# Three-layer attention kernel on one core: mask rows through DRAM, set-up order, a new order of the main pipeline, and repeated small matmuls in the last group

## The chip, the cores and the metric

The kernel runs on one core of a Trainium2 chip. The metric is the device time of one execution in microseconds (us); lower is better. Engines are called by what they are: TensorE (PE in the rows; PEld is its weight load), VectorE (DVE), ScalarE (ACT), GpSimd (POOL), and SyncE (SP), which here only issues DMAs. Every engine runs its own instruction list in order and waits on semaphores for the others.

## The reference

128 sequences of 64 tokens and 128 features go through three transformer layers with 8 heads. Layer 0 works on `ctx` (call the result y), layer 1 on `x`, layer 2 takes queries and keys from layer 1's result and values from y. Layers 0 and 2 have a feed-forward part of width 512, layer 1 has none.

```python
def attention(q, k, v, src_mask, dam, zero_pad, gammas):
    scores = einsum('bhqd,bhkd->bhqk', q, k) / sqrt(dk)
    sc = softmax(where(dam, scores, NEG)) * src_mask * dam     # first softmax
    dist = sqrt(clip((sum(sc) - cumsum(sc)) * |i - j|, 0))     # a scan over the keys
    te = clip(exp(dist * -softplus(gammas)), 1e-5, 1e5)
    scores = softmax(where(src_mask & dam, scores * te, NEG))  # second softmax
    if zero_pad: scores[:, :, 0, :] = 0
    return einsum('bhqk,bhkd->bhqd', scores, v)

y = layer(1, ctx, ctx, ctx, True, P(0))
x = layer(1, x, x, x, False, P(1))
return layer(0, x, x, y, True, P(2))
```

The mask `dam` is made per layer and head from 64 hidden bits: entry (i, j) takes the bit at an index that depends on i and j only through their difference, so every row of the mask is the row before it, shifted by one.

## The kernel before

**Groups and tiles.** Eight sequences are a group, 16 groups in all. A group in one layer is a block of four tiles; a tile is two sequences, 128 query rows by 8 heads x 64 keys, hence the 128x512 shapes. There are 16 x 3 x 4 = 192 tiles.

**A tile's way.** scores (TensorE, L458 for the mask and L461) - row maximum and subtraction (VectorE, `max1` L774, `shift1` L781) - exponential (ScalarE, `exp1` L621) - scan and sum (VectorE, `scan` L789, `den1_of` L795) - two multiplications (GpSimd, `decayed` L948, `distances` L955) - logarithm and two exponentials (ScalarE, `logs`, `roots`, `decays`, L626 to L637) - product and maximum (VectorE, `logits` L806, `max2` L810) - subtraction (GpSimd, `shift2` L959) - transposes (TensorE, `logitsT`, L411) - exponential (ScalarE, `probs` L643) - product with the values (TensorE, `weighted` L487) - division (VectorE, `rden2_of` L816, `attend` L824).

**Rounds and steps.** The program is a software pipeline written out by hand. A round has 12 steps, one for each tile of a group's layers 0 and 1 and of layer 2 of the group before. In step r every engine's `step(i, r)` runs its stages of several tiles, each with a lag: `stage(i, r, 2, logits)` is the product of the tile that entered two steps ago. Rounds run from -1 to 17: round 0 has no tiles of layer 2, rounds 1 to 15 have all twelve, round 16 has only the four of layer 2 of the last group, round 17 none. Rounds 2 to 13 are a hardware loop.

**Jobs.** Projections and feed-forward work are jobs: `key`, `value`, `attT` (transpose of the attention result), `proj` (output projection and residual), `var` (variance for a norm), `ff1` (four chunks), `acc` and `ff2`. The table `SCHEDULE` puts each into one of 36 parts of a round, three to a step; TensorE executes it in that part, ScalarE takes its result one part later, VectorE scales a norm two parts later (`norms(..., 2, scale)`). A job's result lies in one of three PSUM banks, and TensorE waits until the bank's last user has been read. After a `key` job SyncE issues eight DMAs that spread the keys from `kh` over `kx` (L394); the next block's scores wait for them.

**Set-up.** VectorE makes the 24 mask rows in `hidden`; ScalarE's queue writes each of them 64 times to DRAM (`skew`, L582), waits, and reads a shifted copy for every row of a tile, twice (L594). GpSimd turns these into `mask_bias` (L939). `prepare_weights` transposes and centres weights on TensorE and copies them on ScalarE; it stands behind the scores of tile 0 on TensorE and behind the first `key` on ScalarE (`rounds`, L188).

Of the kernel before, what the change touches and what calls it, by code (L numbers as in the profile page):

```python
# [27 lines left out]
BT = P // S  # L28
# [23 lines left out]
    0: [('acc', 0, -1, 0)],  # L52
    1: [('acc', 0, -1, 1)],
    2: [('attT', 1, -1, 0)],
    3: [('acc', 0, -1, 2)],
    4: [('value', 0, 0, 0)],
    6: [('ff2', 0, -1, 0)],
    7: [('var', 0, -1, 2), ('key', 1, 0, 0)],
    10: [('proj', 1, -1, 0), ('value', 1, 0, 0), ('var', 1, -1, 1), ('attT', 2, -2, 0)],
    12: [('proj', 2, -2, 0)],  # L60
    13: [('var', 2, -2, 1)],
    15: [('value', 2, -1, 0), ('key', 2, -1, 0)],
    16: [('ff1', 2, -2, 0), ('ff1', 2, -2, 1)],
    17: [('ff1', 2, -2, 2), ('acc', 2, -2, 0), ('acc', 2, -2, 1)],
    21: [('ff1', 2, -2, 3)],
    22: [('acc', 2, -2, 2)],
    23: [('ff2', 2, -2, 0)],
    25: [('var', 2, -2, 2), ('key', 0, 1, 0)],
    27: [('attT', 0, 0, 0)],
    28: [('proj', 0, 0, 0)],  # L70
    29: [('var', 0, 0, 1)],
    32: [('ff1', 0, 0, 0), ('ff1', 0, 0, 1), ('ff1', 0, 0, 2), ('ff1', 0, 0, 3)],
# [111 lines left out]
def rounds(eng, step, rest=None):  # L184


    for i in range(FIRST_ROUND, LOOP_FROM):
        if i == 0 and rest:  # L188
            rest()
        for r in range(STEPS):  # L190
            step(i, r)
    with eng.Fori(LOOP_FROM, LOOP_TO) as i:
        for r in range(STEPS):
            step(i, r)
    for i in range(LOOP_TO, LAST_ROUND + 1):
        for r in range(STEPS):
            step(i, r)


def build(nc, x, ctx, kW, vW, oW, vectors, gammas, alphas, w1, b1, w2, gumbel, out):  # L200
    with ExitStack() as stack:
# [69 lines left out]
        skew = nc.dram_tensor("skew", [L * H, S * (SKEW + 1)], F32, kind="Internal").ap()  # L271
# [136 lines left out]
        def _(pe):  # L408
# [62 lines left out]

            def logitsT(i, layer, c, t):
# [3 lines left out]
                transposes(psT, [W[t][:, g * P:(g + 1) * P] for g in range(HP)], logitsT_ready)  # L476

            def weighted(i, layer, c, t):
# [11 lines left out]
                last.then_inc(weighted_ready, 1)  # L490

            def job(i, place, kind, layer, c, chunk):
# [27 lines left out]
                elif kind == "proj":  # L520
# [8 lines left out]
                    nc.tensor.matmul(dst[:], oWT[:, layer], attT[:], start=False, stop=True).then_inc(ready[kind], 1)  # L529
                elif kind == "var":  # L530
                    pe.wait_ge(square_done, job_count(i, kind, layer, c, chunk))
                    nc.tensor.matmul(dst[:], average[:], square[:], start=True, stop=True).then_inc(ready[kind], 1)  # L532
                elif kind == "ff1":
# [3 lines left out]
                elif kind in ("acc", "ff2"):  # L537
# [8 lines left out]
                    if kind == "ff2":  # L546
                        last.then_inc(ready[kind], 1)

# [23 lines left out]
        def _(act):  # L572
# [12 lines left out]
            nc.scalar.mul(hkb[:, 0:2], cols[:, HKB, 0:2], 0.5).then_inc(setup_act, 1)  # L585
            act.wait_ge(gammas_loaded, 16)
# [5 lines left out]
            act.wait_ge(skew_written, 16)  # L592
            for n in range(BT):
                nc.scalar.dma_start(shifted_mask[n * S:(n + 1) * S].rearrange("p l h k -> p (l h) k"),  # L594
                                    bass.AP(skew.tensor, S, [[SKEW, S], [S * (SKEW + 1), L * H], [1, S]])).then_inc(skew_read, 16)

# [117 lines left out]
            def step(i, r):  # L714
                stage(i, r, 2, roots)
# [306 lines left out]
```

## Time and profile before

| what | us |
|---|---|
| runs, median of 3 (lowest to highest) | 1175.03 (1173.71 to 1176.72) |
| the profiled execution | 1172.95 |
| its span, first to last instruction | 1171.2 |
| TensorE busy in the span | 1041.8 (89%) |
| VectorE busy | 977.0 (83%) |
| ScalarE busy | 938.0 (80%) |
| GpSimd busy | 789.6 (67%) |
| one round of the loop, by the repeating rows | 66.75 |

The profiled execution is 1.75 us longer than its span, and 2.08 us below the median. "Busy" of TensorE includes the modelled ends of pipelined matmuls. In the chain of waits each row is the work that released the next one; "issue" is time in which the engine waited for nothing that is shown. A bracket behind a timeline row is the idle time before it and what ended it.

### The profile page before, as it was taken

To read this page: it belongs to the slowest core of one execution; us is meant where nothing else is said; L and a number is where in the kernel's file an instruction comes from. 1 tells how busy PE (TensorE), PEld (TensorE's weight loads), DVE (VectorE), ACT (ScalarE), POOL (GpSimd) and SP (SyncE) were. 2 spreads that over 40 slices of the span, in tenths; PEclk is the share of its full clock that TensorE was granted. 3 is DMA by queue.
4 is the path that set the end of the run, shared out by engine and by line. 5 is a ranking of instruction groups with operands and counts; after the bars stand their busy time and mean duration, and the time that the engine had idled before them with its cause. 6 is when DMAs were issued, how large, how long until landed. Compare 5 with 4: busy or idle time off the path is not lost.

```text
span 1171.2 us, 21694 instructions
## 1 busy us (share of the span) xinstructions
PE 1041.8 (89%) x6558; PEld 536.1 (46%) x6654; DVE 977.0 (83%) x1848; ACT 938.0 (80%) x1654; POOL 789.6 (67%) x610
## 2 busy tenths in 40 slices
PE   1778899999999999999999999999999999999866
PEld 0443444454444444444544445444544545454422
DVE  5667989989898998989898998989899898989270
ACT  2567888888988888888988888898888888898542
POOL 5465777767676776767777776767777676867150
PEclk9889999999999999999999999999999999999977
DMA  6101110010101100110111001010110011000000
GB/s 156 28 18 36 29 36 16 31 36 27 43 29 36 36 18 27 36 36 27 37 35 36 16 31 34 27 45 27 36 36 23 23 36 37 28 23 15 9 11 9
DMA packets 29717, 37.26 MB, mean 32 GB/s; under 512 B 11076, under 2 KB 13044, under 8 KB 29684
## 3 DMA queue, kind: packets, MB, share of 16 engines
q1 hardware_dynamic: 25032, 35.28, 10.7%
q10 hardware_dynamic: 4652, 1.57, 0.7%
q8 instruction: 17, 0.28, 0.1%
q14 instruction: 16, 0.13, 0.0%
HBM read 19.26 MB, written 4.98 MB: 21 GB/s over the span
## 4 chain that ended last, share of the span: by engine, by line
PE 55%; DVE 16%; ACT 12%; issue 12%; DMA 2%; SPq 1%; POOL 1%; ACTq 0%; DVEq 0%; POOLq 0%
PE psS L461 10%; PE psJ L535 10%; PE psJ L544 6%; PE psJ L532 5%; PE psO L487 4%; ACT vx L665 3%; DVE neg L774 3%; DVE W L789 3%; PE psJ L506 3%; PE psT L411 3%; ACT square L682 3%; PE psJ L514 3%; PE psJ L524 3%; PE psJ L529 3%; PE psS L458 2%
## 5 line engine op out<-in xcount | busy, mean ns | idle before, releaser
L959 POOL TENSOR_TENSOR W<-W,neg 128x512 f32<-128x512 f32 x192 | 334.8, 1744 | 144.3 <-DVE neg L810 144.3
L948 POOL TENSOR_TENSOR W<-W,decay 128x512 f32<-128x512 f32 x192 | 243.5, 1268 | 84.1 <-DVE W L789 84.1
L955 POOL TENSOR_TENSOR W<-W,rden 128x512 f32<-128x512 f32 x192 | 200.1, 1042 | 111.6 <-DVE rden L799 102.8
L789 DVE TENSOR_TENSOR_SCAN W<-E,keep 128x512 f32<-128x512 f32 x192 | 255.3, 1330 | 15.4 <-ACT E L621 14.2
L461 PE MATMUL psS<-kx,kh 128*64 128x512 f32 x768 | 212.2, 631 | 5.9 <-DMA kx<-kh 2.5
L774 DVE TENSOR_REDUCE neg<-psS 128x8 f32<-128x512 f32 x192 | 131.4, 684 | 86.6 <-PE psS L461 86.4
L487 PEld LDWEIGHTS psO<-vx,PT 128*64 128x64 f32 x3072 | 124.2, 141 | 121.2 <-issue 115.1
L621 ACT ACTIVATE E<-E 128x512 f32<-128x512 f32 x192 | 119.5, 623 | 52.2 <-DVE E L781 50.7
L626 ACT ACTIVATE W<-W,small 128x512 f32<-128x512 f32 x192 | 137.9, 718 | 5.7 <-POOL W L955 5.3
L643 ACT ACTIVATE PT<-psT 128x512 f32<-128x512 f32 x192 | 112.3, 585 | 33.0 <-PE psT L411 32.7
L806 DVE SCALAR_TENSOR_TENSOR W<-W,psS 128x512 f32<-128x512 f32 x192 | 125.6, 654 | 9.0 <-ACT W L637 9.0
L781 DVE TENSOR_TENSOR E<-psS,neg 128x512 f32<-128x512 f32 x192 | 132.6, 690 | 0.4
L535 PE MATMUL psJ<-xfT,w1T 128*128 128x512 f32 x256 | 127.9, 624 | 5.4 <-DVE xfT L850 3.7
L544 PE MATMUL psJ<-hT,w2T 128*128 128x512 f32 x256 | 131.3, 606 | 0.0
L411 PEld LDWEIGHTS psT<-identf,W 128*128 128x128 f32 x768 | 97.4, 144 | 72.0 <-issue 57.4
L810 DVE TENSOR_REDUCE neg<-W 128x8 f32<-128x512 f32 x192 | 129.9, 677 | 0.2
L411 PE MATMUL psT<-identf,W 128*128 128x128 f32 x768 | 118.5, 278 | 12.8 <-POOL W L959 6.8
L487 PE MATMUL psO<-vx,PT 128*64 128x34 f32 x3072 | 121.6, 224 | 8.0 <-ACT PT L643 7.2
L795 DVE TENSOR_REDUCE den<-E 128x8 f32<-128x512 f32 x192 | 126.6, 660 | 0.0
L637 ACT ACTIVATE W<-W 128x512 f32<-128x512 f32 x192 | 121.0, 630 | 6.1
L632 ACT ACTIVATE W<-W 128x512 f32<-128x512 f32 x192 | 120.3, 627 | 4.2
L532 PE MATMUL psJ<-square,average 128*128 128x512 f32 x160 | 89.6, 642 | 27.0 <-ACT square L682 23.9
(106 smaller groups left out, 1339.0 us busy)
## 6 DMA issues: line engine op xcount, KB each, us to landing
kx<-kh SPq DMA_DIRECT2D x384, 32.0 KB, 1.9
xT<-in_ctx SPq DMA_DIRECT2D x16, 256.0 KB, 2.6
xT<-in_x SPq DMA_DIRECT2D x16, 256.0 KB, 2.8
xres<-in_ctx SPq DMA_DIRECT2D x16, 256.0 KB, 2.7
xres<-in_x SPq DMA_DIRECT2D x16, 256.0 KB, 2.7
out<-outT SPq DMA_DIRECT2D x16, 256.0 KB, 2.1
skew<-hidden ACTq DMA_DIRECT2D x1, 768.0 KB
hT<-skew ACTq DMA_DIRECT2D x2, 384.0 KB, 5.5
```

The lines of the kernel that those rows point to most:

```text
L411: last = nc.tensor.transpose(dst[:, n * P:(n + 1) * P], src, identf[:])
L461: last = nc.tensor.matmul(bank(layer, t)[b * S:(b + 1) * S, :], kh[:, layer, tok], kx[layer][:, :, tok], start=False, stop=True, skip_grou ...
L487: last = nc.tensor.matmul(psO[b * S:(b + 1) * S, g * VW:(g + 1) * VW], PT[t % 2][:, g, b * S:(b + 1) * S], vx[layer][:, t * BT + b, g, :], ...
L532: nc.tensor.matmul(dst[:], average[:], square[:], start=True, stop=True).then_inc(ready[kind], 1)
L535: nc.tensor.matmul(dst[:], w1T[:, ffn[layer], chunk * P:(chunk + 1) * P], xfT[:], start=True, stop=True).then_inc(ready[kind], 1)
L544: last = nc.tensor.matmul(dst[:], w2T[:, ffn[layer], chunk, :], hT[:, chunk, :], start=False, stop=(kind == "ff2"))
L626: nc.scalar.activation(W[t][:], W[t][:], ACT.Ln, bias=tiny).then_inc(log_done, 1)
L774: nc.vector.tensor_reduce(neg1[:, t], per_head(bank(layer, t)[:]), AX_X, ALU.max, negate=True).then_inc(max1_done, 1)
L789: nc.vector.tensor_tensor_scan(W[t][:, ::-1], E[t][:, 1:H * S + 1][:, ::-1], keep[:, BMASK[layer]][:, ::-1], 0.0, ALU.add, ALU.mult).then_ ...
L948: nc.gpsimd.tensor_tensor(W[t][:], W[t][:], decay[:, layer], ALU.mult).then_inc(decay_done, 1)
L955: nc.gpsimd.tensor_tensor(per_head(W[t][:]), per_head(W[t][:]), over_keys(rden1[:, t]), ALU.mult).then_inc(dist_done, 1)
L959: nc.gpsimd.tensor_tensor(per_head(W[t][:]), per_head(W[t][:]), over_keys(neg2[:, t]), ALU.add).then_inc(shift2_done, 1)
```

## The change

- The mask rows are written to DRAM once, reversed, and the read-back uses overlapping addresses; GpSimd reads them backwards. ScalarE's wait for the write and its two reads move ahead of the three small `gam` operations. GpSimd's clearing of `kx[2]` moves behind the first layer's mask.
- `prepare_weights` runs before the last step of round -1, so ahead of the scores of tile 0.
- `SCHEDULE` is another table, and the orders inside a step change on TensorE, ScalarE and VectorE.
- In the last round TensorE repeats a bf16 matmul of 128x512 into a scores bank that nobody reads (`spin`): 3 or 4 times at the stages of the last two tiles, 4 behind `proj` and `ff2`, 10 behind the first `var`.

```diff
 SCHEDULE = {
-    10: [('proj', 1, -1, 0), ('value', 1, 0, 0), ('var', 1, -1, 1), ('attT', 2, -2, 0)],
+    9: [('proj', 1, -1, 0)],
+    10: [('var', 1, -1, 1), ('attT', 2, -2, 0)],
+    11: [('proj', 2, -2, 0)],
...
     for i in range(FIRST_ROUND, LOOP_FROM):
-        if i == 0 and rest:
-            rest()
         for r in range(STEPS):
+            if rest and (i, r) == (FIRST_ROUND, STEPS - 1):
+                rest()
             step(i, r)
...
+            def spin(i, count):
+                if isinstance(i, int) and i == LAST_ROUND:
+                    for _ in range(count):
+                        nc.tensor.matmul(psS[0][:], identb[:], causal_bias[:, 0], start=True, stop=True, skip_group_check=True)
```

The order of a step on TensorE:

```diff
             def step(i, r):
                 jobs(i, PARTS * r)
+                stage(i, r, 3, logitsT)
                 stage(i, r, 1, causal)
-                stage(i, r, 3, logitsT)
                 jobs(i, PARTS * r + 1)
+                jobs(i, PARTS * r + 2)
                 stage(i, r, -1, scores)
                 stage(i, r, 3, weighted)
-                jobs(i, PARTS * r + 2)
```

The write of the mask rows, and the order of a step on ScalarE:

```diff
-            nc.scalar.dma_start(bass.AP(skew.tensor, 0, [[S * (SKEW + 1), L * H], [SKEW + 1, S], [1, SKEW]]),
-                                hidden[:].unsqueeze(1).to_broadcast([L * H, S, SKEW])).then_inc(skew_written, 16)
+            nc.scalar.dma_start(skew[:], hidden[:]).then_inc(skew_written, 16)
...
             def step(i, r):
+                norms(i, PARTS * r + 1)
+                jobs(i, PARTS * r)
                 stage(i, r, 2, roots)
                 stage(i, r, 2, decays)
                 jobs(i, PARTS * r + 1)
-                jobs(i, PARTS * r)
+                norms(i, PARTS * r)
+                stage(i, r, 3, probs)
                 stage(i, r, 0, exp1)
-                stage(i, r, 3, probs)
                 jobs(i, PARTS * r + 2)
-                norms(i, PARTS * r)
+                norms(i, PARTS * r + 2)
                 stage(i, r, 1, logs)
-                norms(i, PARTS * r + 1)
-                norms(i, PARTS * r + 2)
```

The order of a step on VectorE:

```diff
             def step(i, r):
                 stage(i, r, 1, scan)
+                norms(i, PARTS * r + 2, 2, scale)
+                norms(i, PARTS * r + 1, 2, scale)
+                norms(i, PARTS * r, 2, scale)
                 stage(i, r, 1, den1_of)
...
                 stage(i, r, 4, rden2_of)
+                stage(i, r, 1, rden1_of)
                 stage(i, r, 0, shift1)
-                stage(i, r, 1, rden1_of)
```

**Set-up on TensorE.** Before, from the first `key` job (L506) on: scores of tile 0 (L458, L461), then the weights (L417 and on).

```order
L506 MATMUL psJ1<-xT,kWT 128x512
L458 MATMUL psS0<-mask_bias,identb 128x512
L461 MATMUL psS0<-kx0,kh 64x512 x2
L417 MATMUL psJ2<-centre,oWn 128x128 x3
L417 MATMUL psJ0<-centre,w2n 128x128 x4
```

And now, the end of the weights and what follows (line numbers are those of the changed file; L461 and L464 are the scores, L520 is the `key` job, L528 `value`):

```order
L448 MATMUL psT<-cols,identf 128x1
L461 MATMUL psS0<-mask_bias,identb 128x512
L464 MATMUL psS0<-kx0,kh 64x512 x2
L520 MATMUL psJ1<-xT,kWT 128x512
L528 MATMUL psJ0<-vWT,xT 128x128 x4
L461 MATMUL psS1<-mask_bias,identb 128x512
```

The weights moved ahead of the scores of tile 0, and layer 1's `key` of the first group stands between the scores of tiles 0 and 1; it used to come with step 2.

**Step 3 of a loop round on TensorE.** Before: `causal` (L469), `logitsT` (L411), then `proj` of layer 1 (L524, L529), `value` (L514), `var` (L532) and `attT` of layer 2 (L411 on psJ2), then the scores.

```order
L469 MATMUL psS2<-causal_bias,identb 128x512
L411 MATMUL psT<-identf,W0 128x128 x4
L524 MATMUL psJ1<-xres,centre 128x512
L529 MATMUL psJ1<-attT,oWT 128x512
L167 REGISTER_ALU
L514 MATMUL psJ2<-vWT,xT 128x128 x4
L531 REGISTER_ALU
L532 MATMUL psJ0<-square,average 128x512
L167 REGISTER_ALU
L411 MATMUL psJ2<-identf,att 128x128 x4
L455 ISA
L458 MATMUL psS1<-mask_bias,identb 128x512
```

Now, the same step:

```order
L538 MATMUL psJ0<-xres,centre 128x512
L543 MATMUL psJ0<-attT,oWT 128x512
L414 MATMUL psT<-identf,W0 128x128 x4
L471 REGISTER_ALU
L472 MATMUL psS2<-causal_bias,identb 128x512
L546 REGISTER_ALU
L547 MATMUL psJ1<-square,average 128x512
L414 MATMUL psJ2<-identf,att 128x128 x4
L538 MATMUL psJ1<-x1T,centre_g 128x512
L540 REGISTER_ALU
L542 REGISTER_ALU
L543 MATMUL psJ1<-attT,oWT 128x512
```

`value` went elsewhere, `proj` of layer 2 (L538 and L543 on psJ1) came in ahead of the scores, and jobs stand behind `causal` instead of behind `logitsT`.

**The end on TensorE.** Before, from the transposes of the last tile:

```order
L411 MATMUL psT<-identf,W3 128x128 x4
L487 MATMUL psO<-vx2,PT1 64x34 x8
L411 MATMUL psJ2<-identf,att 128x128 x4
L524 MATMUL psJ0<-x1T,centre_g 128x512
L529 MATMUL psJ0<-attT,oWT 128x512
L532 MATMUL psJ2<-square,average 128x512
L535 MATMUL psJ0<-xfT,w1T 128x512
```

Now:

```order
L414 MATMUL psT<-identf,W3 128x128 x4
L480 MATMUL psS0<-causal_bias,identb 128x512 x3
L499 MATMUL psO<-vx2,PT1 64x34 x8
L480 MATMUL psS0<-causal_bias,identb 128x512 x4
L414 MATMUL psJ2<-identf,att 128x128 x4
L538 MATMUL psJ1<-x1T,centre_g 128x512
L543 MATMUL psJ1<-attT,oWT 128x512
L480 MATMUL psS0<-causal_bias,identb 128x512 x4
L547 MATMUL psJ2<-square,average 128x512
L480 MATMUL psS0<-causal_bias,identb 128x512 x10
L552 MATMUL psJ2<-xfT,w1T 128x512
```

The L480 rows are the repeated matmuls; each stands ahead of an instruction that waits for another engine's answer.

## Rows read from the trace of the kernel before

**Rows 1.** Windows, one round of the loop: length, busy of PE, PEld, DVE, ACT, POOL, granted clock, DMA.

```profile
507.50:574.25 66.75, 63.09 (x410) 32.59 (x414) 60.11 (x114) 57.83 (x102) 48.30 (x36) 1.00 0.12 31
```

**Rows 2.** Waits in that round: who <- for whom, total us, times, longest.

```profile
DVE neg L774 <- PE psS L461: 4.2, 4, 2.1
...
PE psJ L532 <- ACT square L682: 1.1, 1, 1.1
```

**Rows 3.** Timeline (start, us), VectorE's scan, which opens each of its steps.

```profile
570.89 1.21 DVE L789 TENSOR_TENSOR_SCAN W<-E,keep 128x512 f32<-128x512 f32 x1
...
579.24 1.22 DVE L789 TENSOR_TENSOR_SCAN W<-E,keep 128x512 f32<-128x512 f32 x1
...
595.20 1.22 DVE L789 TENSOR_TENSOR_SCAN W<-E,keep 128x512 f32<-128x512 f32 x1
...
599.69 1.21 DVE L789 TENSOR_TENSOR_SCAN W<-E,keep 128x512 f32<-128x512 f32 x1
```

**Rows 4.** Timeline, ScalarE in a stretch without a wait.

```profile
581.93 1.55 ACT L665 COPY vx<-psJ 64x256 f32<-64x256 f32 x4
...
583.50 0.69 ACT L657 ACTIVATE kh<-psJ,hkb 128x512 f32<-128x512 f32 x1
...
584.09 0.62 ACT L621 ACTIVATE E<-E 128x512 f32<-128x512 f32 x1
```

**Rows 5.** Chain of waits in the round (start, us, what), TensorE behind `weighted`.

```profile
508.41 1.05 PE psJ L524 x2
509.47 0.87 PE psJ L529 x2
```

**Rows 6.** Chain of waits in the set-up.

```profile
4.34 12.55 DMA skew<-hidden
...
18.58 0.70 ACT kh L657
...
26.36 1.91 PE psS L461 x4
```

**Rows 7.** Timeline of the set-up.

```profile
6.84 3.47 DVE L746 MEMSET kx<- 128x4096 f32 x1 [0.92 <-DVE vx L744]
...
19.30 5.01 SPq L394 DMA_DIRECT2D kx<-kh  x8
...
28.19 0.58 PE L417 MATMUL psJ<-centre,oWn 128*128 128x128 f32 x1
...
36.19 0.63 ACT L621 ACTIVATE E<-E 128x512 f32<-128x512 f32 x1
...
36.85 1.22 DVE L789 TENSOR_TENSOR_SCAN W<-E,keep 128x512 f32<-128x512 f32 x1 [7.03 <-ACT E L621]
```

**Rows 8.** DMA view of the first 30 us: the last weight load, us to landing.

```profile
b1c<-in_L_xattn_b SPq DMA_DIRECT2D x1, 6.0 KB, 6.9
```

**Rows 9.** Page, DMA issues: the key DMAs, median us from issue to landing.

```profile
kx<-kh SPq DMA_DIRECT2D x384, 32.0 KB, 1.9
```

**Rows 10.** Timeline, the first scores of layer 1 in round 0.

```profile
52.41 0.38 PE L458 MATMUL psS<-mask_bias,identb 128*128 128x512 bf16 x1 [2.99 <-DMA kx<-kh]
```

**Rows 11.** Timeline of round 16.

```profile
1105.17 1.54 ACT L665 COPY vx<-psJ 64x256 f32<-64x256 f32 x4
...
1106.74 0.69 ACT L657 ACTIVATE kh<-psJ,hkb 128x512 f32<-128x512 f32 x1
```

**Rows 12.** Chain of waits: the four `ff1` in round 0, then three in the last round.

```profile
84.93 3.67 PE psJ L535 x8
...
1153.12 5.46 PE psJ L535 x6
```

**Rows 13.** Chain of waits of the last round.

```profile
1145.59 1.71 PE psJ L524 x2
```

**Rows 14.** Windows at the end, columns as in rows 1: the granted clock.

```profile
1126.00:1128.00 2.00, 1.68 (x5) 0.40 (x5) 1.97 (x3) 1.30 (x3) 1.83 (x2) 0.50 0.00 0
...
1150.00:1152.00 2.00, 0.80 (x2) 0.00 (x0) 0.00 (x0) 1.13 (x2) 0.00 (x0) 0.99 0.00 0
```

More of the change, by code:

```diff
@@ L51 @@
 SCHEDULE = {
[L52 to L58, printed above, removed]
-    10: [('proj', 1, -1, 0), ('value', 1, 0, 0), ('var', 1, -1, 1), ('attT', 2, -2, 0)],
-    12: [('proj', 2, -2, 0)],
-    13: [('var', 2, -2, 1)],
[L62 to L72, printed above, removed]
+    0: [('attT', 1, -1, 0), ('key', 1, 0, 0)],
+    1: [('acc', 0, -1, 0)],
+    2: [('value', 0, 0, 0)],
+    3: [('acc', 0, -1, 1)],
+    5: [('acc', 0, -1, 2), ('ff2', 0, -1, 0)],
+    7: [('var', 0, -1, 2)],
+    9: [('proj', 1, -1, 0)],
+    10: [('var', 1, -1, 1), ('attT', 2, -2, 0)],
+    11: [('proj', 2, -2, 0)],
+    13: [('var', 2, -2, 1)],
+    14: [('key', 2, -1, 0)],
+    15: [('ff1', 2, -2, 0)],
+    17: [('value', 1, 0, 0), ('ff1', 2, -2, 1)],
+    18: [('ff1', 2, -2, 2)],
+    19: [('acc', 2, -2, 0), ('ff1', 2, -2, 3)],
+    22: [('value', 2, -1, 0), ('acc', 2, -2, 1), ('acc', 2, -2, 2)],
+    24: [('ff2', 2, -2, 0)],
+    25: [('attT', 0, 0, 0), ('var', 2, -2, 2)],
+    27: [('proj', 0, 0, 0)],
+    28: [('var', 0, 0, 1)],
+    29: [('key', 0, 1, 0)],
+    31: [('ff1', 0, 0, 0)],
+    32: [('ff1', 0, 0, 1)],
+    33: [('ff1', 0, 0, 2), ('ff1', 0, 0, 3)],
 }
@@ L270, in build @@
         dist_ij = sb("dist_ij", [P, H * S])
-        skew = nc.dram_tensor("skew", [L * H, S * (SKEW + 1)], F32, kind="Internal").ap()
+        skew = nc.dram_tensor("skew", [L * H, SKEW], F32, kind="Internal").ap()
         loaded = sem("loaded")
@@ L476, in logitsT @@
                 transposes(psT, [W[t][:, g * P:(g + 1) * P] for g in range(HP)], logitsT_ready)
+                if layer == 2 and t >= 2:
+                    spin(i, 3)
             def weighted(i, layer, c, t):
@@ L490, in weighted @@
                 last.then_inc(weighted_ready, 1)
+                if layer == 2 and t >= 2:
+                    spin(i, 4)
             def job(i, place, kind, layer, c, chunk):
@@ L591, in _ @@
             nc.scalar.activation(gam[:, 3, :], gam[:, 2, :], ACT.Ln, bias=one).then_inc(setup_act, 1)
[L592 to L595, printed above, removed]
             def prepare_weights():
@@ L746, in zero @@
                     nc.vector.memset(kx[n][:].rearrange("p h t -> p (h t)"), 0.0).then_inc(layer_zeroed, 1)
-            setup(nc.vector.memset(hidden[:, 0:S], 0.0))
+            setup(nc.vector.memset(hidden[:, S:SKEW], 0.0))
             for t in range(TB):
@@ L937, in _ @@
                     rows = slice(n * S, (n + 1) * S)
-                    nc.gpsimd.affine_select(out=per_head(mask_bias[rows, l]), in_=shifted_mask[rows, l], compare_op=ALU.is_ge,
+                    nc.gpsimd.affine_select(out=per_head(mask_bias[rows, l]), in_=shifted_mask[rows, l][:, :, ::-1], compare_op=ALU.is_ge,
                                                   fill=0.0, base=-BMASK[l], pattern=[[0, H], [1, S]], channel_multiplier=-1).then_inc(mask_ready, 1)
                     pool.wait_ge(mask_ready, BT * l + n + 1)
+                if l == 0:
+                    nc.gpsimd.memset(kx[2][:].rearrange("p h t -> p (h t)"), 0.0).then_inc(last_zeroed, 1)
             pool.wait_ge(setup_dve, SETUP_DVE)
```

20 lines of the change are left out of this document (12 added, 8 removed).

## The prediction

> **What bounds the kernel now.** I read the page first, for the busy shares, then windows for one round of the loop [rows 1]. A round takes 66.75 us; TensorE is busy 63.1 of them, VectorE 60.1, ScalarE 57.8, at a granted clock of 1.00. None is idle for long and none is full. The waits of that round [rows 2] show both directions: VectorE waits 4.2 us for scores, TensorE 1.1 us for a square. So the bound changes hands inside the round, and what counts is how evenly the steps are loaded. The scans' start times show it [rows 3]: the step from 570.89 to 579.24 takes 8.35 us, that from 595.20 to 599.69 takes 4.49. An even 4.49 would be 53.9 us. Around the loop stand three stretches bound by latency: the set-up, round 0 with its wait for the spread keys, and everything behind the last group's feed-forward part. There the chain of waits is the view to read.
>
> **Set-up.** The DMA that writes the mask rows stands in the chain for 12.55 us, from 4.34 to 16.89; behind it in ScalarE's queue are the two reads, and behind them the first `key` copy at 18.58 [rows 6]. Its 768 KB become 12 KB. No row shows that write; the nearest bounds are a load beside it, 6.9 us [rows 8], and the small key transfers, 1.9 us [rows 9]. I take 2.5 us, nearer to the small ones, because it has a queue of its own. Then the reads are issued at 7 to 8.5 us, the `gam` operations follow, and `key` is copied at about 9.5. The eight key DMAs take 5.0 us to issue [rows 7] and 1.9 more to land [rows 9]; VectorE clears `kx[0]` until 10.3 [rows 7], so the keys are in place at about 17.3. The other branch is later: the weights. Their last load is issued at 5.4 and takes 6.9 us [rows 8], so they are in at about 12.3. From the first weight transpose (28.19) to ScalarE free for the first exponential (36.19) is 8.0 us [rows 7]. That makes 20.3 us; scores of tile 0 cost about 2.5 (four passes of a slow TensorE, 1.91 in [rows 6], and the mask's pass), maximum and subtraction 1.4, and one `key` job with its copy now stands between, 1 to 2 us. First exponential at 25.5 to 26.5, first scan at 26 to 27, against 36.85: 10 us. Bounds: 6 us if the reads, now among the weight loads, hold the mask back, 12 if the weights come early. GpSimd's clearing of `kx[2]`, 3.5 us by VectorE's like one [rows 7], moved behind the first mask, is hidden as long as layer 1 starts 10 us later, as it does.
>
> Before, round 0 then loses 2.99 us to the keys of layer 1 [rows 10]; that job moves from part 7 to part 0, three steps ahead of its use, and the wait goes. Set-up in all: **-13 us** (-9 to -15).
>
> **Round 0's second half.** The `key` of the next group moves from part 25 to part 29, behind `attT`, `proj` and `var`. Its seven microseconds of DMAs were hidden by them and now run beside `ff1` alone; `attT` moves up one step at the same time. I reckon +1 us (0 to +3). In round 1 the keys of layer 1 again come early and a wait of about 3 us goes. Together **-2 us** (-4 to +1).
>
> **The loop.** I sum TensorE's and ScalarE's work between one tile's scores and the next. Units: a 512-column fp32 product is 0.87 us, but 1.05 when it follows the short products of `weighted` [rows 5]; on ScalarE a `value` copy costs 1.57, any other job 0.59, an exponential 0.52 [rows 4]; a tile alone costs TensorE 2.3, ScalarE 3.1, VectorE 4.49 [rows 3], and 0.66 more where a norm is scaled. Before, part 10 holds four jobs: TensorE 6.7 us and ScalarE 7.8 in one step, the 8.35 us of [rows 3]; the next-heaviest are 6.4 and 6.3. Now ScalarE's heaviest step is 5.8, but TensorE's are 7.5 (step 3, with both `proj`) and 6.7 (step 0). Taking the largest engine of every step, a round is 68.8 before and 68.4 now: 0.4 less. Taking pairs of steps, since three scores banks let an engine run about one step ahead, the mean of the two ways to pair is 66.6 before, close to the measured 66.75, and 65.1 now: 1.5 less. A third count goes the same way: some 20 fp32 jobs a round stand behind short products and pay the 0.18 us of [rows 5], and 12 will, since jobs now follow `causal`, whose 512 columns cover the weight load: 1.5 us of TensorE's 63. Against it: `proj` of layer 2 waits for ScalarE's logarithm of `var` (same bank) and then for `attT`, with the next scores queued behind it, perhaps 0.5 us. I take -1.3 us a round, nearer to the pairs, as they reproduce the row. Rounds 1 to 15 have all twelve tiles: 15 x 1.3 = **-20 us** (bounds +4 and -33, from +0.3 and -2.2 a round).
>
> The Trainium skill bears on the third count: "TensorE: Matmul & The Clock Gate", section "Architectural detail: the array is 16× 32×32, not 1× 128×128", says that TensorE may pull a weight load ahead of matmuls in flight. By it alone every weight load could be hidden, the reorder would be worth nothing there, and the loop's term would shrink to the 0.4 to 1.5 of the balance; the 1.05 against 0.87 of [rows 5] says that pulling ahead does not hide it behind short products.
>
> **Round 16.** `value` of layer 2 stands ahead of `key` on both engines; its four copies at 1105.17 delay the key copy to 1106.74 [rows 11], and its products cost TensorE about 1 us. Now `key` comes first, and `proj` of layer 1 gets a bank that is free. The keys go out earlier, and nothing else is late next, since scores wait for nothing but them: **-2.7 us** (-1 to -3.5).
>
> **The last tile.** After a pause TensorE runs at half clock, 0.50 at 1126, back at 0.99 by 1150 [rows 14]. At 1.2 instead of 2.4 GHz half of `proj` takes 1.71 [rows 13] against 1.05 [rows 5], and three `ff1` 5.46 [rows 12] against 3.67 x 6/8 = 2.75: 2 x 0.65 + 2.7 us, and about 0.5 in the transposes. The repeats begin at tile 2, when the clock is already at half. A bf16 pass of 512 columns is a quarter of the 0.87, 0.22 us, and 0.43 at half clock. Seven at 0.43 are 3.0 us, of which the waits for ScalarE and VectorE cover half; twice, but the second time perhaps at full clock, where 0.22 each fits the gap. So the gain of 4.5 is paid for with about 1.5: **-3 us** (-5 to +2, if the clock stays down and every repeat counts double, ten behind `var` being 4.3 us against a gap of 2.3).
>
> **Sum** against the profiled execution: 1172.95 - 13 - 2 - 20 - 2.7 - 3 = 1132.3. The median of the runs lies 2.1 above that execution, so 1134.4, say **1134 us**.
>
> **Rivals.**
> 1. *The loop gains more.* If TensorE's shorter weight stalls and the balance add up, -2.7 us a round, 64.0 against 63.1 busy now: 40 instead of 20, 1114 us. For it: two counts that are independent. Against: VectorE alone needs 57.7 by rows and exchanges the bound with the others. 22%.
> 2. *The loop gives nothing.* Steps 0 and 3 are as heavy as the ones removed. The plain sum of step maxima says 0.4 us. Then 1134 + 20 = 1154 us or, with 0.4 a round, 1148. 22%.
> 3. *Slower.* In step 3 TensorE stands still in `proj` of layer 2 until ScalarE has done `proj`'s square, `probs`, `exp1` and the logarithm, and the scores of the next tile are queued behind. ScalarE in turn now takes jobs ahead of `roots` and `exp1`, so one that waits for TensorE holds the exponential that VectorE needs. If this circle costs 3.3 us a round, 15 x 3.3 = 50 are lost against 21 gained elsewhere: 1204 us. It ends above 1175 from 1.4 us a round on. Against it: ScalarE has 9 us of slack in the round [rows 1] and the wait it replaces was of the same kind [rows 2]. 6%. The Trainium skill, same page and section, says that ScalarE and VectorE take their queues strictly in order; by that rule such a wait is never stepped over, which is what gives the rival its price.
> 4. *The set-up does not do what it says.* The small write or the shifted reads land as late as before, because they share the queues with the weights: 10 of the 13 us stay, 1144 us. 5%.
>
> The forecast has 45%. A measurement of this kernel tells 0.3% (3.5 us) from no change. Faster by more than that is all but rival 3 and bad combinations: 93%; within it 2%; slower 5%. The range takes in the forecast's own 1122 to 1144, most of rivals 1 and 2, and leaves out 2 in 10: 1109 to 1157.
>
> **What would show it.** Scan starts in a loop round should repeat after 65.4 us, with no step over 7.8; 66.3 or more is rival 2, 64.2 or less rival 1. The first scan should start at 26 to 27 us and no scores should wait for layer 1's keys in round 0. In step 3 a wait of TensorE for ScalarE's logarithm or `attT` above 1 us is rival 3. At the end, `ff1` three times should take 2.7 to 3 us at a granted clock of 1.00; if they still take 5.4, the repeats only cost. I would be most wrong if the order of stages, of which I costed little, matters more than the balance of jobs.

## The result, and the profile after

The changed kernel takes 1117.62 us, median of 4 runs (1115.57 to 1118.45), against 1174.37 (1172.77 to 1176.72) before: a ratio of 0.9513 (95% interval 0.9491 to 0.9534). The forecast was 1134 in 1109 to 1157. It came out 16 us lower: the direction and the range held, one large term did not. The profiled execution of after is 1118.45 us, so 54.5 us below that of before; the start times of VectorE's scans divide this up.

| stretch | forecast, us | measured, us |
|---|---|---|
| up to the start of round 1 (scan of tile 8 at 83.7, was 92.0) | -12 | -8.3 |
| round 1 (59.1, was 63.0) | -4.3 | -3.9 |
| rounds 2 to 15 (889.0, was 927.8) | -18.2 | -38.8 |
| round 16, to the last scan (48.7, was 48.8) | -2.7 | -0.1 |
| from the last scan to the end | -3 | -3.4 |

A loop round, by its repeating scans, takes 63.80 us instead of 66.75. Windows of after, the same columns as [rows 1]:

```profile
483.50:547.30 63.80, 62.58 (x414) 32.90 (x412) 59.67 (x116) 57.56 (x103) 47.58 (x36) 1.00 0.12 33
```

TensorE's busy time fell by 0.51 us (62.58 against 63.09), its idle time from 3.66 to 1.22: of the 2.95 us of a round, 2.44 are idle time that has gone. TensorE is now the bound, 98% busy (the ends of its matmuls are modelled). Which idle time went can be read from TensorE's own waits. Before, in that round (who <- for whom, total us, times, longest), beside the 1.1 for the square in [rows 2]:

```profile
PE psS L458 <- DVE W L806: 0.8, 1, 0.8
PE psJ L411 <- ACT vx L665: 0.6, 1, 0.6
```

The first is the mask's pass of the scores, which waits until `logits` has read the scores bank. The second is `attT` of the old part 10, which waits for a bank that the copy of `value` is still reading. The 1.1 us are `var` one step earlier: its `square` stands behind `roots` and `decays` in ScalarE's old order. None of the three is left after the change. The waits in that round, after:

```profile
POOL W L976 <- DVE neg L826: 8.5, 12, 0.9
...
DVE x1T L866 <- ACT rstd L713: 1.6, 1, 1.6
...
PE psJ L538 <- ACT rstd L702: 0.3, 1, 0.3
DVE neg L790 <- PE psS L464: 0.3, 1, 0.3
```

VectorE waits 0.3 us for scores, not the 4.2 of [rows 2]. TensorE's wait in `proj` of layer 2 for ScalarE's logarithm (L538 on `rstd`), which rival 3 was made of, is 0.3. GpSimd's 8.5 were 9.0 before: it has slack. The scans, after, against [rows 3]:

```profile
540.53 1.21 DVE L805 TENSOR_TENSOR_SCAN W<-E,keep 128x512 f32<-128x512 f32 x1
547.29 1.21 DVE L805 TENSOR_TENSOR_SCAN W<-E,keep 128x512 f32<-128x512 f32 x1
...
568.30 1.81 DVE L805 TENSOR_TENSOR_SCAN W<-E,keep 128x512 f32<-128x512 f32 x1 [0.40 <-ACT E L637]
574.65 1.22 DVE L805 TENSOR_TENSOR_SCAN W<-E,keep 128x512 f32<-128x512 f32 x1
```

The heaviest steps are these two, 6.76 and 6.35 us; nine of the other ten lie between 4.8 and 5.4.

The set-up, timeline of after (L600 writes the mask rows, L605 reads them back):

```profile
4.27 0.60 ACTq L600 DMA_DIRECT2D skew<-hidden  x1
...
8.36 2.06 ACTq L605 DMA_DIRECT2D hT<-skew  x2
...
11.19 0.67 ACT L673 ACTIVATE kh<-psJ,hkb 128x512 f32<-128x512 f32 x1
...
12.00 1.62 PE L420 MATMUL psJ<-centre,oWn 128*128 128x128 f32 x6 [4.01 <-POOL keep L947]
...
17.70 1.38 POOL L954 TENSOR_SCALAR_AFFINE_SELECT mask_bias<-hT 64x512 bf16<-64x512 f32 x2 [5.78 <-DMA hT<-skew]
...
22.84 0.61 PE L461 MATMUL psS<-mask_bias,identb 128*128 128x512 bf16 x1 [0.58 <-ACT b1c L631]
...
28.70 1.22 DVE L805 TENSOR_TENSOR_SCAN W<-E,keep 128x512 f32<-128x512 f32 x1 [1.78 <-ACT E L637]
```

The write took 4.1 us from its issue to that of the reads, where it took 12.55 [rows 6]. The weights begin at 12.00, as forecast (for GpSimd's constants, not for their load), but last until 22.8: 10.8 us, not 8.0. Windows of those stretches, after (columns as in [rows 1]; the last ones are the granted clock, DMA share and GB/s):

```profile
12.00:16.00 4.00, 4.00 (x19) 4.00 (x20) 3.08 (x6) 3.49 (x9) 0.00 (x0) 1.00 1.39 172
16.00:22.80 6.80, 6.26 (x45) 6.17 (x44) 4.61 (x4) 1.07 (x7) 4.90 (x4) 0.83 0.18 34
22.80:28.00 5.20, 5.16 (x14) 2.09 (x15) 1.38 (x2) 0.54 (x1) 2.54 (x4) 0.56 0.00 0
```

Two us of the missing 2.8 are in the first 22 products, here in the chain of before and then of after:

```profile
28.26 3.01 PE psJ L417 x22
12.00 5.03 PE psJ L420 x22
```

The weight loads, the reads and the key transfers run beside them (172 GB/s), but they are not the reason. The same code in two of the kernels below tells them apart: with ScalarE's old order TensorE has 11 of these products in a us beside 167 GB/s, and the kernel before has 12 with no DMA at all (first row: ScalarE's old order; second: before),

```profile
16.00:17.00 1.00, 1.00 (x11) 1.00 (x10) 0.44 (x3) 0.61 (x2) 0.00 (x0) 1.00 1.41 167
30.00:31.00 1.00, 1.00 (x12) 1.00 (x11) 0.00 (x0) 0.59 (x1) 0.00 (x0) 1.00 0.00 0
```

and with repeats begun earlier eight small products of the weights take 1.70 us where they took 0.89 before, with next to no DMA left (6 GB/s from 17.3 to 25.1):

```profile
21.32 1.70 PE psT L437 x8
```

So for much of these stretches TensorE ran at about half its pace, as in the first `key` product at 5.92 (2.08 us, 1.02 in a loop round). The column of the granted clock does not show it: it reads 1.00 up to 20 us whatever the pace, in the kernel before too, where the four passes of [rows 6] took 1.91 us at 1.00 and take 1.08 in a loop round. Most of the rest of the 2.8 us are the last eight small products (1.46 us, 0.89 before), at a granted clock of 0.63 between 20 and 22 us; the first scores then run at 0.56.

The end, chain of waits of after (L480 are the repeats):

```profile
1089.40 1.82 PE psS L480 x4
1091.22 0.85 PE psT L414 x4
...
1097.12 0.86 PE psS L480 x4
...
1101.40 3.00 PE psJ L552 x6
```

and the granted clock there:

```profile
1090.00:1092.00 2.00, 2.00 (x8) 1.30 (x7) 0.00 (x0) 0.00 (x0) 0.00 (x0) 0.50 0.00 0
1092.00:1094.00 2.00, 2.00 (x23) 1.01 (x22) 0.41 (x2) 0.60 (x1) 0.00 (x0) 0.93 0.00 0
```

The clock comes back at about 1092, while the last tile is on its way, and six passes of `ff1` take 3.00 us instead of the 5.46 of [rows 12].

### The profile page after: what moved, and what is told of

Its sections match the earlier page's. It is cut to its first block, busy times and chain, and to the rows that moved or that the text cites. A ratio compares the mean times of both kernels' runs of the same rounds, so it can differ in the third digit from the quotient of the medians.

```text
span 1116.7 us, 21855 instructions
## 1 busy us (share of the span) xinstructions
PE 1044.8 (94%) x6686; PEld 545.9 (49%) x6686; DVE 971.4 (87%) x1848; ACT 932.9 (84%) x1654; POOL 776.4 (70%) x610
## 4 chain that ended last, share of the span: by engine, by line
PE 63%; DVE 10%; issue 10%; ACT 8%; POOL 6%; SPq 1%; DMA 1%; DVEq 0%; ACTq 0%; POOLq 0%
PE psS L464 11%; PE psJ L561 10%; PE psJ L552 10%; PE psT L414 5%; PE psO L499 5%; PE psJ L528 4%; PE psJ L547 3%; POOL W L976 3%; PE psS L461 3%; PE psJ L559 2%; PE psS L472 2%; PE psJ L538 2%; ACT rstd L713 2%; ACT attT L687 2%; DVE W L822 2%
## 5 line engine op out<-in xcount | busy, mean ns | idle before, releaser
L976 POOL TENSOR_TENSOR W<-W,neg 128x512 f32<-128x512 f32 x192 | 320.7, 1670 | 139.3 <-DVE neg L826 139.3
L805 DVE TENSOR_TENSOR_SCAN W<-E,keep 128x512 f32<-128x512 f32 x192 | 260.7, 1358 | 21.6 <-ACT E L637 20.2
L464 PE MATMUL psS<-kx,kh 128*64 128x512 f32 x768 | 212.2, 631 | 0.0
L822 DVE SCALAR_TENSOR_TENSOR W<-W,psS 128x512 f32<-128x512 f32 x192 | 129.8, 676 | 18.9 <-ACT W L653 18.9
L659 ACT ACTIVATE PT<-psT 128x512 f32<-128x512 f32 x192 | 113.3, 590 | 33.8 <-PE psT L414 33.5
L414 PE MATMUL psT<-identf,W 128*128 128x128 f32 x768 | 122.2, 283 | 16.7 <-POOL W L976 16.6
L414 PEld LDWEIGHTS psT<-identf,W 128*128 128x128 f32 x768 | 92.5, 144 | 86.9 <-issue 82.9
L561 PE MATMUL psJ<-hT,w2T 128*128 128x512 f32 x256 | 128.6, 605 | 0.0
L797 DVE TENSOR_TENSOR E<-psS,neg 128x512 f32<-128x512 f32 x192 | 122.9, 640 | 0.1
L707 ACT ACTIVATE hT<-psJ,b1c 128x512 f32<-128x512 f32 x128 | 87.3, 682 | 32.8 <-PE psJ L552 28.7
```

The costliest lines, as they stand in the source:

```text
L414: last = nc.tensor.transpose(dst[:, n * P:(n + 1) * P], src, identf[:])
L464: last = nc.tensor.matmul(bank(layer, t)[b * S:(b + 1) * S, :], kh[:, layer, tok], kx[layer][:, :, tok], start=False, stop=True, skip_grou ...
L561: last = nc.tensor.matmul(dst[:], w2T[:, ffn[layer], chunk, :], hT[:, chunk, :], start=False, stop=(kind == "ff2"))
L805: nc.vector.tensor_tensor_scan(W[t][:, ::-1], E[t][:, 1:H * S + 1][:, ::-1], keep[:, BMASK[layer]][:, ::-1], 0.0, ALU.add, ALU.mult).then_ ...
L822: nc.vector.scalar_tensor_tensor(W[t][:], W[t][:], TE_MIN, bank(layer, t)[:], ALU.max, ALU.mult).then_inc(logits_done, 1)
L976: nc.gpsimd.tensor_tensor(per_head(W[t][:]), per_head(W[t][:]), over_keys(neg2[:, t]), ALU.add).then_inc(shift2_done, 1)
```

## The experiments

The open question was the loop: where do 2.95 us a round come from, when the working found 1.3? The theories: the table evens the steps (balance); the orders save weight stalls; the orders remove waits between engines. Ratios are to the kernel before, with 95% intervals.

**The table alone.** The kernel before with the new table (and, since the table counts on it, ScalarE's jobs of a step's first part ahead of those of the second; without that swap nothing would make TensorE wait for ScalarE's read of the bank `psJ0` before it writes it again, so there is no time for the table quite alone):

```diff
-    10: [('proj', 1, -1, 0), ('value', 1, 0, 0), ('var', 1, -1, 1), ('attT', 2, -2, 0)],
+    9: [('proj', 1, -1, 0)],
+    10: [('var', 1, -1, 1), ('attT', 2, -2, 0)],
...
-                jobs(i, PARTS * r + 1)
                 jobs(i, PARTS * r)
+                jobs(i, PARTS * r + 1)
```

> The kernel before with the new table, and on ScalarE one swap that the table needs: the jobs of a step's first part ahead of those of its second. Set-up, other orders and end as before. The orders alone cost 6.0 us a round (72.75), so theory B is out. Theory A (balance): the table is what gains, and a round is 64 to 65, the time 1137 to 1150 (3 us of it from layer 1's keys, early in round 0). Theory C (fit): table and orders gain only together; the table alone is between -0.5 and +6 us a round, 1165 to 1265, for the same reason as the orders alone: a job's result is waited for by an engine whose list has it at another place.

Measured 1172.71 us, 0.9995 (0.9975 to 1.0016), a round of 66.58:

```profile
511.70:578.28 66.58, 63.68 (x414) 32.43 (x415) 58.88 (x116) 57.32 (x103) 47.09 (x36) 1.00 0.12 32
```

The heaviest step fell from 8.35 to 6.81 us as the balance says, yet the round is only 0.17 shorter: the other eleven steps together grew by 1.4 (now 5.70, 4.66, 5.48, 6.81, 6.36, 5.79, 5.60, 5.00, 5.79, 5.14, 5.74, 4.50). Balance alone gives next to nothing. Not even the wait for layer 1's keys, which is gone here too, shows in the total: the first scan comes at 40.68 instead of 36.85.

**The orders alone.** The kernel before with the old table and all three new step orders (those of TensorE are shown):

```diff
+                stage(i, r, 3, logitsT)
                 stage(i, r, 1, causal)
-                stage(i, r, 3, logitsT)
                 jobs(i, PARTS * r + 1)
+                jobs(i, PARTS * r + 2)
                 stage(i, r, -1, scores)
                 stage(i, r, 3, weighted)
-                jobs(i, PARTS * r + 2)
```

> The kernel before with only the new orders inside a step on TensorE, ScalarE and VectorE; table, set-up and end as before. Theory A: a round stays within 0.5 us of 66.75 and the time within 8 us of before, 1166 to 1178. Theory B: a round of 64 to 65, time 1133 to 1150, because fp32 jobs no longer stand behind short products. Theory C: under 1 us a round either way, possibly slower, since the orders were made for the other table.

Measured 1267.58 us against 1176.84, 1.0774 (1.0737 to 1.0810), rounds of 72.75, two of them 74.22: 6 us longer, worse than any of the three theories. The step with the old part 10 went from 8.35 to 9.76 us. So neither part brings the gain alone; it comes only with both.

**Each engine's old order put back into the changed kernel.** VectorE:

```diff
                 stage(i, r, 1, scan)
-                norms(i, PARTS * r + 2, 2, scale)
-                norms(i, PARTS * r + 1, 2, scale)
-                norms(i, PARTS * r, 2, scale)
                 stage(i, r, 1, den1_of)
```

> The changed kernel with VectorE's order inside a step of before: reciprocal behind shift1, scaling of norms late in the step. If VectorE's early scaling is what lets the next feed-forward chunk and projection start on time, TensorE waits for xfT and x1T, and a round takes 65 us or more, 1136 or more. If VectorE only follows, a round stays within 0.5 us of 63.8 and the time within 1115 to 1125.

Measured 1181.43 us, 1.0065 (1.0046 to 1.0083), rounds of 67.4 and 69.1 in turn. Waits in one of 69.1:

```profile
ACT hT L707 <- PE psJ L552: 6.7, 5, 3.6
DVE W L805 <- ACT E L637: 4.5, 3, 2.8
DVE neg L790 <- PE psS L464: 3.6, 5, 2.1
PE psJ L552 <- DVE xfT L866: 3.3, 2, 2.4
```

A late norm (`xfT`) holds TensorE's `ff1`, behind which the scores are queued, and ScalarE's `hT`, behind which the exponential is queued. On average a round takes 4.5 us more. ScalarE:

```diff
-                norms(i, PARTS * r + 1)
-                jobs(i, PARTS * r)
                 stage(i, r, 2, roots)
                 stage(i, r, 2, decays)
+                jobs(i, PARTS * r)
                 jobs(i, PARTS * r + 1)
-                norms(i, PARTS * r)
-                stage(i, r, 3, probs)
                 stage(i, r, 0, exp1)
+                stage(i, r, 3, probs)
```

> The changed kernel with ScalarE's order inside a step of before (roots, decays, jobs, exp1, probs, jobs, norms and logs mixed), but jobs in order of their parts. Theory C1: ScalarE's order is the one that must fit the table, since norms behind logs delay the scaling that VectorE now does at the start of its step: a round of 66 or more, 1150 or more, with VectorE waiting for rstd over 2 us a round. Theory C2: another engine's order is the one; then a round stays at 63.8 to 64.6 and the time at 1117 to 1130.

Measured 1150.08 us, 0.9793 (0.9758 to 0.9827), 66.03 a round: 2.2 more. Its windows:

```profile
500.00:566.03 66.03, 63.06 (x414) 32.75 (x413) 59.29 (x115) 56.62 (x103) 48.35 (x37) 1.00 0.12 32
```

and its largest wait of ScalarE, for the subtraction that the exponential needs; `exp1` now stands ahead of `probs`:

```profile
ACT E L637 <- DVE E L797: 5.9, 7, 1.3
```

VectorE's three waits for `rstd` in its `normed`, `x1T` and `xfT` come to 3.8 us, so theory C1 holds. Of that order only the place of the first part's jobs:

```diff
-                jobs(i, PARTS * r)
                 stage(i, r, 2, roots)
                 stage(i, r, 2, decays)
+                jobs(i, PARTS * r)
```

> The changed kernel with ScalarE's jobs of a step's first part behind roots and decays instead of ahead of them; TensorE's order as changed, so all of a step's jobs are done by TensorE ahead of the scores. Theory (circle): without TensorE's late jobs nothing waits at that place, so the move changes little, within 0.7 us a round: 1110 to 1128 us. Rival: jobs ahead of roots are what keeps TensorE's banks free, and a round takes over 65 us, above 1135.

Measured 1136.72 us, 0.9679 (0.9646 to 0.9712), 64.88 a round: 1.1 of the 2.2, between the two theories (over 0.7, but not over 65 us). TensorE's busy time is as before the move (62.63); in its waits 0.6 us for the spread keys and 0.4 for `logits` are new. TensorE:

```diff
-                stage(i, r, 3, logitsT)
                 stage(i, r, 1, causal)
+                stage(i, r, 3, logitsT)
                 jobs(i, PARTS * r + 1)
-                jobs(i, PARTS * r + 2)
                 stage(i, r, -1, scores)
                 stage(i, r, 3, weighted)
+                jobs(i, PARTS * r + 2)
```

> The changed kernel with TensorE's order inside a step of before: causal, logitsT, jobs, scores, weighted, jobs. The prediction's third count: fp32 jobs behind short products pay 0.18 us each, 20 instead of 12 of them, so a round gets 1.5 us longer, 65.3, time 1139 to 1142. Rival (slack): TensorE is 62.6 of 63.8 us busy and the weight stalls are hidden by its queue, so under 0.5 us a round, 1117 to 1125. Rival (fit): jobs of the last part now miss ScalarE's slot one part later, and a round takes over 66.5 us, above 1157.

Measured 1264.91 us, 1.0782 (1.0716 to 1.0849), rounds of 72.3 to 75.6: 8.5 to 12 more, the largest effect of all; on average 73.3, so 9.5 more. The pair of `causal` and `logitsT`, taken alone below, is 0.87 of it; the rest is the place of the third part's jobs. Its timeline, one turn:

```profile
586.24 0.38 PE L461 MATMUL psS<-mask_bias,identb 128*128 128x512 bf16 x1
...
587.46 0.61 PE L499 MATMUL psO<-vx,PT 128*64 128x34 f32 x16
...
588.00 1.16 PE L528 MATMUL psJ<-vWT,xT 128*128 128x128 f32 x8
...
589.27 1.56 ACT L681 COPY vx<-psJ 64x256 f32<-64x256 f32 x4 [2.35 <-PE psJ L528]
...
590.86 0.63 ACT L648 ACTIVATE W<-W 128x512 f32<-128x512 f32 x1
591.52 0.63 ACT L653 ACTIVATE W<-W 128x512 f32<-128x512 f32 x1
...
592.18 0.69 DVE L822 SCALAR_TENSOR_TENSOR W<-W,psS 128x512 f32<-128x512 f32 x1 [2.22 <-ACT W L653]
...
592.92 0.39 PE L461 MATMUL psS<-mask_bias,identb 128*128 128x512 bf16 x1 [2.25 <-DVE W L822]
```

This is a closed circle. TensorE does the job behind `weighted`; ScalarE, whose queue has that job's copy (`vx`) ahead of `roots` and `decays`, stands 2.35 us; VectorE's `logits` (L822) waits for `decays`; TensorE's next scores wait for the bank that `logits` frees, and behind them stands the next job. A turn costs 6.68 us (586.24 to 592.92, the mask passes of two steps) though no engine is full. What the circle takes from TensorE stands in the waits of a round of 72.3:

```profile
PE psS L461 <- DVE W L822: 7.3, 6, 2.3
```

The Trainium skill, "TensorE: Matmul & The Clock Gate", section "Architectural detail: the array is 16× 32×32, not 1× 128×128", says that ScalarE and VectorE take their queues strictly in order; the 2.35 us agree, as the `W` of `roots` was ready at 586.91, by the logarithm at 586.19.

**The circle opened.** The same kernel, with ScalarE's first part behind `decays` too:

> The changed kernel with TensorE's order of before, which costs 8.5 us a round or more (72.3 to 75.6), and ScalarE's jobs of a step's first part behind roots and decays. Theory (circle): TensorE does the third part's jobs behind weighted, ScalarE takes their results at the head of its next step, ahead of roots and decays, VectorE's product waits for decays, and TensorE's next scores wait for that product; with the jobs behind decays the circle is open and most of the 8.5 us come back: a round of 64 to 67, 1120 to 1165 us. Rival: TensorE's order is slow by itself (late results for everybody), and the round stays above 70 us, above 1205.

Measured 1168.33 us, 0.9948 (0.9927 to 0.9969); most rounds 66.9, some 67.6; the average is 67.1, at the upper end of the theory, and the time 3 us beyond it. The wait of the scores for `logits` is down to

```profile
PE psS L461 <- DVE W L822: 2.2, 2, 1.5
```

So the circle is shown to be the cause of 6.2 of the 9.5 us. The other 3.3 are not explained by it. On a kernel with TensorE's new order this same edit costs 1.1 us a round, here it gains 6.2. The value of an order on one engine has no sign until the other's is given.

**Causal ahead of the transposes.** From the changed kernel, one pair on TensorE:

```diff
-                stage(i, r, 3, logitsT)
                 stage(i, r, 1, causal)
+                stage(i, r, 3, logitsT)
```

> The changed kernel with one pair swapped back on TensorE: causal ahead of logitsT, so the jobs of a step's second and third part stand behind the 128-column transposes again instead of behind causal's 512 columns. The prediction's third count (0.18 us for each fp32 job behind short products, some 8 of them a round) says 1.2 to 1.5 us a round more: 65.0 to 65.3, 1135 to 1140 us. Rival: these stalls end in TensorE's slack; a round within 0.4 us of 63.8, 1115 to 1123 us.

Measured 1129.46 us, 0.9618 (0.9591 to 0.9645), 64.67 a round:

```profile
500.00:564.67 64.67, 62.69 (x413) 32.34 (x412) 60.54 (x116) 57.83 (x103) 46.70 (x36) 1.00 0.12 32
```

The pair is worth 0.87 us, but TensorE's busy time differs by only 0.11; the other 0.76 is idle time. A shorter weight stall, which would be in the busy time as it is in the 1.05 of [rows 5], is at most a small part of it. The idle time is one wait, that of the scores for the bank that `logits` frees, which the changed kernel does not have:

```profile
PE psS L461 <- DVE W L822: 0.9, 1, 0.9
```

Both theories missed: 0.87 lies between 0.4 and 1.2. Why `logits` comes too late when the transposes stand behind `causal` was not separated.

**The set-up alone,** on the kernel before:

```diff
-            nc.scalar.dma_start(bass.AP(skew.tensor, 0, [[S * (SKEW + 1), L * H], [SKEW + 1, S], [1, SKEW]]),
-                                hidden[:].unsqueeze(1).to_broadcast([L * H, S, SKEW])).then_inc(skew_written, 16)
+            nc.scalar.dma_start(skew[:], hidden[:]).then_inc(skew_written, 16)
...
+            if rest and (i, r) == (FIRST_ROUND, STEPS - 1):
+                rest()
```

> The kernel before with only the new set-up: mask rows written once, weights ahead of the first scores, the clearing on GpSimd later; table and orders as before, so layer 1's keys still come late. In the changed kernel the first scan starts at 28.7 us instead of 36.85, 8.2 less. My theory: the gain of the set-up is carried to the end one for one, time 8 to 11 us less than before, 1163 to 1166, and the first scan at 27 to 28 (without the key job ahead of it). Rival: the wait of scores for layer 1's keys in round 0 grows by what is won, since their chain is paced by something else; then under 5 us are won, 1169 to 1174.

Measured 1164.64 us, 0.9908 (0.9875 to 0.9942), 11 to 12 us below the 1176.84 of the runs beside it, where the theory had 8 to 11. The first scan is at 28.84, the last at 1122.87 instead of 1131.60: the 8 us at the start arrive whole at the end, behind 66.75 us rounds. The rest of the gain is the end, which from the last scan on takes 36.2 us as in the changed kernel, and not 39.6 as before, though this program has no repeats. From its chain there:

```profile
1143.74 2.81 PE psJ L535 x6
```

and its granted clock, back before that:

```profile
1136.00:1138.00 2.00, 2.00 (x6) 1.06 (x6) 0.00 (x0) 0.89 (x2) 0.00 (x0) 0.50 0.00 0
1140.00:1142.00 2.00, 1.10 (x2) 0.30 (x2) 0.00 (x0) 0.72 (x2) 0.00 (x0) 1.00 0.00 0
```

**No repeats,** the changed kernel with the loop in `spin` left out:

```diff
-                if isinstance(i, int) and i == LAST_ROUND:
+                if False:
```

> The changed kernel without the repeated matmuls at the end. In the changed kernel the last scan starts 36.2 us before the end, before the change 39.6. Theory: the repeats bring all of that; without them 3.0 to 3.5 us more, 1120.5 to 1121.5, with three ff1 at about 5.4 us. Rival: the 3.4 us come from other bank and job order in the last round, and the repeats bring under 1 us: 1117 to 1118.5.

Measured 1120.90 us (1119.84 to 1122.34), 0.9525 (0.9495 to 0.9556); the last scan is at 1080.77, 39.3 us before the end instead of 36.2. Its chain:

```profile
1090.02 1.10 PE psT L414 x4
...
1094.76 1.71 PE psJ L538 x2
...
1103.40 4.37 PE psJ L552 x6
```

From the last scan to the transposes of the last tile it is 9.25 us without repeats (1080.77 to 1090.02) and 10.74 with them (1080.48 to 1091.22), so the repeats cost 1.5 us there; everything behind, up to `ff1`, is slower without them, 1.4 us of it in `ff1` (4.37 us, not the 5.4 expected). The repeats are worth about 3 us in the profiles and in the medians; the intervals of the two ratios overlap. The other profiles fit this, with a spread that is as large: from the last scan to the end it is 34.5 to 36.3 us in the eight kernels with repeats, and 39.6, 39.3, 38.5, 36.5 and 36.2 in the five without. The table alone is the one with 36.5, and its three `ff1` took 3.00.

**Repeats begun earlier.** 14 behind the last block's `causal` of tile 1 and 7 and 2 behind the first two `weighted`:

```diff
+                if isinstance(i, int) and i == LAST_ROUND - 1 and layer == 2 and c == -1 and t == 1:
+                    keep(14)
...
+                if layer == 2 and isinstance(i, int) and i + c == GROUPS - 1 and t < 2:
+                    keep((7, 2)[t])
```

> The changed kernel with the repeats begun earlier: 14 of the same bf16 matmul behind causal of the last block's second tile, where TensorE now waits 4.0 us and loses its clock, 7 and 2 behind weighted of its first and second tile; they write a projection bank that is free. Theory: the clock stays at 2.4 GHz from there to the end; the fourth tile's scores take 1.1 instead of 2.0 us and the transposes and products of the last two tiles 0.4 less each, and the repeats behind them half: 2 to 3 us less, 1114.5 to 1116. Rival: the repeats arrive late or collide with the waited-for work, and it is 1117 to 1120.

Measured 1118.51 us, 0.9522 (0.9494 to 0.9550). Windows:

```profile
1082.00:1084.00 2.00, 1.96 (x23) 1.18 (x23) 1.97 (x4) 1.51 (x3) 1.89 (x2) 1.00 0.00 0
1090.00:1092.00 2.00, 1.63 (x20) 0.86 (x20) 1.28 (x4) 0.00 (x0) 1.04 (x1) 1.00 0.00 0
```

The clock holds at 1.00 to the end, and from the last scan it is 34.5 us instead of 36.2; but that scan is at 1082.79, 2.3 us later. These were lost in the set-up, which the edit does not touch: the first scan is at 32.02 instead of 28.70 (the slow products shown above), and loop rounds are 63.80 in both. And 34.5 is also what the kernel of the opened circle has, with the old repeats. So the total says nothing against the earlier repeats, but the 1.7 us at the end are within the spread; whether they help stays open. No version has a time below that of the changed kernel.

## Why the prediction was right or wrong

- **Direction, and the set-up.** Right in kind. Weights were the later branch, and the wait for layer 1's keys went (scan of tile 4 at 46.4, was 57.6, so 11.2 of the 13 us). Mis-sized: the first scan is 8.2 us earlier (28.70), not 10. The write took 4.1 us where I chose 2.5 between 1.9 and 6.9. That is only just hidden: the `key` copy behind it ends at 11.86, the weights begin at 12.00. In the two kernels with `causal` first and with the circle opened, whose set-up code is the same, the write took 5.7 us, the weights began at 14.0 and 14.2, and the first of them had its first scan at 30.73. What missed is the 8.0 us for the weights, read from a stretch in which TensorE had its full pace; here the first 22 products took 5.03 us instead of 3.01, the last eight 1.46 instead of 0.89, and all of it 10.8. The Trainium skill, "DMA: Bandwidth & Descriptors", section "Latency and other measured facts", says that memory latency rises with load; the 4.1 to 5.7 us of the 12 KB write, beside the weight loads, go that way, though no run here took the load away.
- **Round 0's second half.** 23.0 us between scans 7 and 8, was 20.9: +2.1 against +1 (0 to +3). Round 1: -3.9 against -4.3. Both within what was said.
- **The loop: the step that failed.** "I take -1.3 us a round, nearer to the pairs". It is -2.95, past even the bound of -2.2, and the time fell where rival 1 (64.0 a round, 1114 us) stood. Nor is rival 1's reason borne out. The balance, which pairs of steps put at 1.5, gives 0.17 by itself. The pairs' mean came near 66.75 by luck: for the new table it says 65.1, and the same table takes 66.58 with the old orders and 63.80 with the new ones, which that count does not see. The weight stalls, put at 1.5, are at most the 0.51 by which TensorE's busy time fell. What is there instead is 2.44 us less of TensorE's idle time: the waits of 1.1 us for the square, 0.8 for the scores bank and 0.6 for the bank that `value`'s copy was reading are gone. They go only when the table and the orders of three engines change together: any one order put back costs 2.2 to 12 us a round, more than the whole gain in all but one case. My working summed work per step and never followed a wait around the engines.
- **Rival 3.** A circle of its kind exists, larger than its 3.3 us a round, but in another kernel, that with TensorE's old order, where opening it gives back 6.2 us a round. I named one half of it, ScalarE's jobs ahead of `roots`, but not what decides: where TensorE does those jobs. It now does all of a step's ahead of the scores, so their results are there when ScalarE asks. The wait in `proj` of layer 2, the rival's other half, is 0.3 us.
- **Round 16.** -2.7 forecast, -0.1 measured. The gap between scans 187 and 188 shrank by 1.0 (33.8, was 34.8); the next scan came 5.93 us later instead of 4.88, which gives it back. I took the earlier key copy for the whole path. In the chain of after VectorE's next sum and maximum now stand behind its scaling of the last norm of the group before, which waited for ScalarE until 1067.68: the new order on VectorE, with its norms first, seems to cost here what the keys bring; no run tested that.
- **The last tile.** -3 forecast, -3.4 measured, 3.1 against the kernel without repeats; the half-clock repeats cost 1.5 us ahead of the last transposes, as the working had it, and are paid back behind. The prices of both levels, taken from rows, were right. Two things were less sure than I wrote. The clock that was back at 0.99 by 1150 had fallen again, to 0.50 from 1152 to 1158, and that is where the 5.46 us of [rows 12] stand. And half clock at the end without repeats is not a rule: `ff1` took 5.46, 4.37 and 4.29 us in three kernels without them, but 2.81 and 3.00 in two others, whose end is no longer than that of the changed kernel. So part of the 3.4 us may be luck.

## What to carry to other kernels

In a pipeline written out by hand, do not price an engine's order by adding up its work: pick one step, write down who waits for whom on every engine, and look for a closed circle through the queues; opening one circle here gave back 6.2 us of a 73 us round. Read the bound engine's waits one by one: three waits of about 1 us were nearly the whole gain. Judge a table of jobs and the orders that consume it together, since each was worth nothing or less alone. And ask the windows how much of the bound engine's time is idle: 3.66 us of a 66.75 us round said from the start that up to that much could be had without less work.

## What the runs showed of the hardware

- A step's peak is not a cost by itself: 8.35 became 6.81 us and the round stayed within 0.17 us.
- Some programs repeat with a period of more than one round: 67.4 and 69.1 us in turn with VectorE's old order, 72.3, 73.9 and 75.6 without a fixed order with TensorE's. A single round's length would have misled.
- TensorE's return to full clock near the end depends on what ran before, not only on the code there: 1090 to 1092 at 0.50 with repeats and 0.93 in the next 2 us, 0.50 from 1084 until about 1106 without, yet 1.00 at 1140, ahead of `ff1` at 1143.74, in the kernel with the old loop and the new set-up.
- The column of the granted clock is no guide in the first 20 us or so of these profiles: it reads 1.00 while the first `key` product takes 2.08 us (1.02 in the loop) and while 22 products of the weights take 5.03 us (3.01 at full pace). There the durations of equal instructions have to be compared.
- Transfers did not slow TensorE's products here: 11 in a us beside 167 GB/s, 12 with none.
- Equal set-up code does not take equal time: the first scan is at 28.70, 29.35 and 32.02 us in the three kernels that do not differ before the end, and between 28.95 and 30.87 in six with the same set-up and other orders. The write of the mask rows (4.1 to 5.7 us) and the stretches at half pace differ. So a gain of 2 us at the end cannot be read from one total.
